# The routed rows' scatter in a pass of a fused graph-attention and expert kernel: from in front of the first group's gathers to in front of the second's

## The edit

The two scatters of a pass and the note that they have landed (`rows_landed`, which also lets VectorE write `ryst` again) each stand one group later. Nothing else is touched; the turns after the last pass keep their order.

```diff
             with pool.Fori(0, idle) as i:
                 for k in range(UNROLL):
-                    if k == 0:
+                    if k == 1:
                         scatter_rows(i)
-                    if k == 1:
+                    if k == 2:
                         rows_landed_only(i)
                     pool_wait(pool, idx_in[k], 16 * i + 16)
                     pool_wait(pool, S["vb_ready"], UNROLL * i + k + 1)
...
             with pool.Fori(0, busy) as n:
                 i = idle + n
                 for k in range(UNROLL):
-                    if k == 0:
+                    if k == 1:
                         scatter_rows(i)
-                    if k == 1:
+                    if k == 2:
                         rows_landed(i, n)
                     if k == 3:
                         add_rows(i, n, 0)
```

## The program it belongs to

```python
xn = _layernorm(x)                                  # no weights
# graph attention, 8 heads of 32
k, q, v = (xn @ W.T + b for each)                   # k and v also through an 8 x 32 x 32 matrix
score = sum(q[dst] * k[src]) * rel_pri / sqrt(32)
ex = exp(score - segment_max(score, dst)[dst])
agg = segment_sum(v[src] * (ex / segment_sum(ex, dst)[dst]), dst)
x = x + (agg @ Wa.T + ba) * alpha + xn * (1 - alpha) + mix(xn)      # mix: linear attention over all nodes
# experts: top 2 of 8, hidden 1024
y = _layernorm(x)
top_w, top_i = top_k(y @ Wg + bg, 2); top_w = softmax(top_w)
x = x + sum over the 2 experts e of top_w * (gelu(y @ W1[e] + b1[e]) @ W2[e] + b2[e])
```

## The kernel as it stood

| | |
|---|---|
| median of 3 runs | 3313.47 us (3312.63 to 3314.89) |
| the profiled execution | 3309.98 us, span 3308.3 us |
| granted TensorE clock, mean | 0.906 of full speed |
| TensorE busy | 2607.1 us (79%) |
| VectorE busy | 2554.7 us (77%) |
| ScalarE busy | 1216.6 us (37%) |
| GpSimd busy | 2240.6 us (68%) |
| gathers `kv<-kv_table,idx` | 1760, that is 55 passes of 32 |
| scatters `routed_rows<-xrow,rowi` | 120, that is 59 turns and one more, two each |
| adds `out<-ryst,rtok` | 96, two for each turn that has them: one turn ahead of the busy loop, 4 in the rest |

### Profiler output for the unedited kernel

How to read it: one execution, slowest core, us unless ns; L and a number is a source line. 1 busy time by engine, 2 the same in 40 slices (tenths; PEclk the granted TensorE clock), 3 DMA queues, 4 the chain that set the end, 5 groups by cost and what they waited for, 6 DMA issues and landing times.

```text
span 3308.3 us, 54643 instructions
## 1 busy us (share of the span) xinstructions
PE 2607.1 (79%) x10885; PEld 2048.3 (62%) x10886; DVE 2554.7 (77%) x6101; ACT 1216.6 (37%) x2811; POOL 2240.6 (68%) x2181
## 2 busy tenths in 40 slices
PE   6478588888877878878787888788888878878698
PEld 4244466666666666666566666666666666656587
DVE  5778688888878888888888888888888888885221
ACT  2123443344433433433443343343334334334322
POOL 6362577777777777777777777777777777772122
PEclk9789799999989998999998988898899989899899
DMA  4366677777777787777778777777777777765463
GB/s 113 68 244 218 200 239 243 239 242 237 227 247 226 220 251 227 231 235 239 219 216 246 232 214 246 214 242 229 230 232 223 235 231 228 235 204 141 131 165 59
DMA packets 409787, 704.63 MB, mean 213 GB/s; under 512 B 117910, under 2 KB 266514, under 8 KB 409626
## 3 DMA queue, kind: packets, MB, share of 16 engines
q0 software_dynamic: 170752, 464.76, 47.7%
q1 hardware_dynamic: 210538, 212.50, 20.3%
q10 hardware_dynamic: 28464, 27.03, 2.7%
HBM read 683.67 MB, written 75.09 MB: 229 GB/s over the span
## 4 chain that ended last, share of the span: by engine, by line
POOL 30%; issue 29%; DVE 14%; DMA 12%; PE 9%; DVEq 3%; SPq 1%; POOLq 1%; ACT 0%; ACTq 0%
POOL kv L408 26%; DMA kv<-kv_table,idx 6%; POOL out L417 3%; PE ps_h L1050 2%; PE ps_y L1059 2%; DMA stg<-x 2%; DVEq L1613 2%; POOL routed_rows L413 2%; DVE prod L1574 1%; PE ps_out L951 1%; DMA routed_rows<-xrow,rowi 1%; DVE wv L1599 1%; PE ps_sum L908 1%; DVE kvst L1354 1%; DMA idx<-sorted_rows 1%
## 5 line engine op out<-in xcount | busy, mean ns | idle before, releaser
L408 POOL DMA_INDIRECT kv<-kv_table,idx x1760 | 1767.6, 1004 | 539.9 <-issue 519.8
L908 PE MATMUL ps_sum<-wv,ident 128*128 128x264 f32 x3536 | 961.3, 432 | 373.0 <-DVE wv L1599 373.0
L908 PEld LDWEIGHTS ps_sum<-wv,ident 128*128 128x128 f32 x3536 | 739.6, 214 | 573.7 <-DVE wv L1599 432.8
L1574 DVE TENSOR_TENSOR prod<-kv,q_ps 128x2048 f32<-128x2048 f32 x220 | 502.5, 2284 | 283.2 <-DMA kv<-kv_table,idx 269.0
L1599 DVE TENSOR_TENSOR wv<-kv,soft_ps 128x1056 f32<-128x1056 f32 x442 | 550.6, 1246 | 4.3 <-PEq L1010 4.3
L1578 DVE TENSOR_REDUCE ex<-prod 128x64 f32<-128x2048 f32 x220 | 501.9, 2282 | 14.9 <-DVE rmine L1715 12.8
L951 PE MATMUL ps_out<-rw,rhid 128*128 128x256 f32 x1904 | 513.1, 430 | 0.0
L951 PEld LDWEIGHTS ps_out<-rw,rhid 128*128 128x128 f32 x1904 | 401.9, 217 | 110.2 <-issue 46.8
L944 PE MATMUL ps_hid<-rxst,rw 128*128 128x256 f32 x1888 | 426.9, 379 | 0.0
L944 PEld LDWEIGHTS ps_hid<-rxst,rw 128*128 128x128 f32 x1888 | 354.1, 190 | 45.7
L1123 ACT COPY m_tab<-nmax 128x8 f32 x220 | 43.9, 199 | 658.0 <-DVE corr L1593 650.8
(11 more groups left out here) (375 smaller groups left out, 3312.0 us busy)
## 6 DMA issues: line engine op xcount, KB each, us to landing
rw<-L_ffn_W SPq DMA_DIRECT2D x120, 1024.0 KB, 7.9
qst<-sorted_rows SPq DMA_DIRECT2D x222, 128.0 KB
kv<-kv_table,idx POOLq DMA_INDIRECT x1760
w_all<-L_ffn_W ACTq DMA_DIRECT2D x16, 1024.0 KB, 8.1
fx<-sorted_rows SPq DMA_DIRECT2D x60, 256.0 KB
rxs<-routed_rows SPq DMA_DIRECT2D x60, 256.0 KB, 3.6
kv_table<-kvst SPq DMA_DIRECT2D x50, 256.0 KB
stg<-x SPq DMA_DIRECT2D x50, 128.0 KB, 2.7
```

The costliest lines, as they stand in the source:

```text
L408: pool.indirect_dma_start(out=dst_ap, out_offset=None, in_=table, in_offset=bass.IndirectOffsetOnAxis(ap=idx_ap, axis=0), bounds_check=bou ...
L908: ins = mm(ps_sum[k % 2][:, 0:SW], ident[:, :], wv[:, s * SW:(s + 1) * SW], start=(s == 0), stop=(s == SLOTS - 1))
L1574: return tt(prod[:, :].rearrange("p (s f) -> p s f", s=SLOTS), kv[k][:, :, 0:D], bcast(q, [P, SLOTS, D]), ALU.mult)
```

## On the chip

The kernel now needs 6.4% more time.

The changed kernel took 3525.67 us (median of 4 runs, 3522.29 to 3528.85) against 3314.18 us for the kernel before on the same chip: a ratio of 1.0636, interval 1.0617 to 1.0654, or 211 us more.

What follows compares the result with a forecast made beforehand. The prediction took GpSimd's queue to bound the kernel. A 6.6 us wait at the add in each of 43 passes adds 284 us to the kernel before, less a little for links closing up: 3590 us, range 3490 to 3650.

Steps and rivals of the forecast that it cites:

- GpSimd's queue bounds the passes, and the change moves no work: GpSimd issues a pass's 32 gathers, two scatters and two adds, some 48 us; no instruction is added or removed.
- The chain from the landing to the add sets the new pass: Second scatter to `ryst` takes 28.8 us against 22.2 us of gathers; GpSimd waits 6.6 us in 43 passes, 284 us.
- Eight gathers, 10.4 us, come between SyncE and the landing it waits for: In every pass, SyncE's wait before loading `rxs` gets eight gathers, 10.4 us, put ahead of the scatters' landing.
- links that close up: Chain links from landing to add, expected to tighten; a little, unsized, taken off the 284 us.
- Waits of the scatters for row numbers vanish, a few microseconds: At GpSimd's scatters, waits for their row numbers disappear, saving a few microseconds in all.
- The passes without adds keep their time: Passes in which GpSimd has no adds should stay within a microsecond of their time.
- The strongest way to the other side, a chain 7 us shorter in most passes: GpSimd never waits at the add, its own work sets the pass: about 3308 us; chance of within 0.2%: 0.06.

## Afterwards

### Why the prediction was right, and which terms were off

**The main cause.** GpSimd stands still in front of the first add of every busy pass, because the add's rows (`ryst`) come late. They are late because SyncE's program holds the fourth group's index and query loads behind the load of the next expert's rows, and that load behind the landing of the scatters, which now are issued eight gathers later; 1 MB of weights stands between the two and holds the index up further. GpSimd's idle time ended by `ryst` grew from 71.5 to 290.4 us, 218.9 us of a span that grew by 218.8 us. With the scatters where the change puts them, but SyncE's index and query loads in front of that wait, the kernel took 3298.49 us, and with SyncE not waiting for the new landing at all 3304.34 us, against 3525.67 us for the change and 3316.09 us for the kernel before beside them. With the weights alone moved behind the index and the query it took 3298.96 us, against 3310.83 us for the kernel before beside it. So the late landing costs the 211 us only together with what stands behind it in SyncE's program.

**GpSimd's queue bounds the passes, and the change moves no work: held.** GpSimd is busy for 2240.6 us before and 2240.8 us after.

**The chain from the landing to the add sets the new pass: held, with sizes off.** The prediction took 28.8 us from the second scatter to `ryst`, 22.2 us of gathers to cover it, and so 6.6 us of standing still in each of 43 passes, 284 us. Measured is a mean of 5.2 us over the busy passes of the timeline, and 218.9 us in all. Over these passes SyncE starts `rxs` a mean of 2.7 us after the second scatter, where 4.1 + 0.3 us were taken; from there to `ryst` it is a mean of 23.8 us, where one pass's 24.35 us were taken; and 0.9 us from `ryst` to the start of the add were left out. Together that is 27.5 us, 5.2 to 5.3 us above the gathers. The mis-sized term is the landing, and it was misread. The 4.1 us are of another transfer on the same line, the 50 scatters of node rows into `sorted_rows` ahead of the main loop; the trace of the kernel before has no landing of the routed rows' scatters. In the changed kernel those land after a median of 2.7 us, and the `sorted_rows` scatters after 4.3 us.

**Eight gathers, 10.4 us, come between SyncE and the landing it waits for: only in part.** From 600 to 2900 us of the kernel before SyncE waited for that landing 4 times, 3.5 us in all, and for VectorE's choice of the expert 48 times, 350.9 us; in the changed kernel it waited for the landing 38 times, 272.6 us. So `rxs` comes 8.9 us later against the last add of the pass before, and not 10.4. The 28.8 us, which start from the scatter, don't hang on this. The 8.9 us are met by a chain that is shorter by 1.8 us (25.7 us before, 23.8 us after) and by 1.9 us of spare time in front of the add; 5.2 us are left.

**3590 us predicted, 3525.67 measured: in the range, 64 us high.** The wait of 5.2 us where 6.6 us were taken, 1.4 us in each of 43 passes, is some 60 us of it; the little that the prediction took off for links that close up was too small.

**Waits of the scatters for row numbers vanish, a few microseconds: the term was undersized.** They were 25.5 us in the kernel before and are gone after; in the changed kernel gathers wait 25.6 us for VectorE's weighing instead of 6.1 us, so little of it is kept. The three runs that keep the scatters late and cure SyncE's order or its wait took 3298.49, 3298.96 and 3304.34 us, each 0.4 to 0.5% under the kernel before. In the traces of the two fastest the gain lies in the 12 passes without adds, 545.9 us (index and query ahead of the wait) and 545.6 us (weights last) against 559.1 us before, and the 43 passes with adds took 2083.9 and 2084.5 us against 2077.0 us. How much of the gain is the wait for row numbers was not tried apart.

**The passes without adds keep their time: held.** From their first gather to their last the 12 passes took 559.1 us before and 555.3 us after, 0.3 us less each. The 43 passes with adds took 2077.0 us before and 2302.8 us after.

**The strongest way to the other side, a chain 7 us shorter in most passes: did not happen.** After the change the chain was between 21.45 and 25.1 us in every busy pass, and GpSimd waited at the add in all 43.

**What did not cause it.** With the note that the scatters have landed moved alone, the kernel took 3314.44 us. The lower granted clock is part of the picture before too: around TensorE's sixteen products behind the turn of `x` the granted clock, whose two levels are 0.5 and 1, is a mean of 0.61 in the pass read before (3.51 us idle in front of the turn) and 0.66 in the pass read after (9.88 us idle), and the sixteen take 6.08 and 5.55 us. The chain from `rxs` to `ryst` has the same length in these two passes (24.35 and 24.44 us). The clock does lengthen the chain in both kernels: in a pass of the run with the index and query ahead of the wait the granted clock was 1.00 there and the same sixteen products took 3.72 us.

**What stays open.** A run that delays SyncE by the full 8.6 us with the scatters in their old place was not had; held back by 2.7 us it took 3330.33 us, 0.55% more, of which in the trace 10.6 us are longer waits for `ryst`. How long the routed rows' scatters take to land in the kernel before is not in its trace.

**The weights in front of the index.** The fourth group's index, 4 KB, lands 7.8 us after its issue (median of 56) when 1 MB of weights is issued ahead of it, in the changed kernel, and 3.1 us after it with the weights behind it. The Trainium skill, page "DMA: Bandwidth & Descriptors", section "Queues, rings and completion order", states that SyncE's queue is one ring on each of the DMA engines and that each of them consumes a ring's descriptors in order. These two medians agree with it.

### What to carry to other kernels

Before moving a transfer, ask which queue waits for its landing, and what else stands behind that wait in that queue's program: here a 4 KB index load behind it, with 1 MB of weights between, carried the loss. A load that a later engine needs soon goes in front of a wait and of a large transfer in the same queue; with the order cured, the late scatters cost nothing and the kernel was 0.4 to 0.5% faster than before the change. Count slack from issue to need along the chain in both orders, with the mean of many passes rather than one. Where one line of the program issues several transfers, look at which of them a time to landing is of.

### What the runs showed of the hardware

- GpSimd's semaphore increments run far ahead of the indirect transfers that it is still issuing. An increment written behind the second group's first gather went out 7.9 us before that gather started (a median of 8.1 us over the busy passes), and one written behind that group's last gather a median of 13.8 us before it. So the lead is no constant; what sets it was not tried. The second increment, seven gathers further on in the program, held SyncE's load back by a median of 2.7 us against the kernel before, where some 9 us were wanted. So a signal from GpSimd's program does not mark how far its transfers have come; a landing does. The Trainium skill, page "GPSIMD Engine Reference", section "Instruction dispatch", says that completion gates what waits on an instruction's semaphore and does not hold back the next Pool instruction. This agrees in kind; that an increment of its own runs 8 to 14 us ahead is what these two runs show.
- The two kinds of scatter of 128 rows differ in their time to landing, and the later place among the gathers changes nothing in it that shows. Those into `routed_rows` (263 values a row) landed after a median of 2.7 us in the changed kernel, 2.7 us with the index and query ahead of the wait, 2.6 us with the weights last, all with the scatters late, and 2.6 us with the scatters early and SyncE held back. Those into `sorted_rows`, ahead of the main loop, landed after a median of 4.1 us in the kernel before and 4.3 us in the changed one. They write longer rows, at another time of the run; which of the two makes the difference was not tried.
